# Row sums in one reduction, the row gate on GpSimd, and a quarter of the transfers begun by ScalarE

## The diff under test

It does five things. The two row sums of a unit become one reduction over both groups, which waits for both loads. `scaled_row_gate` goes from VectorE to GpSimd, ahead of the gate products, and GpSimd's `end_factor` moves between the two products. The 8 loads of the first group of a unit are begun by ScalarE, in pairs, behind two squares of unit t + 2, one square and one sigmoid of unit t - 1, and for unit t + 4 in turn t; SyncE keeps the loads of the second group and all stores. Transfers go in the order of bands 0, 4, 1, 5, 2, 6, 3, 7. ScalarE's `gates` moves ahead of the last evacuation of unit t - 1.

```diff
--- before.py
+++ after.py
@@ -159,6 +159,9 @@
             at = QUAD * (r // 2) + r % 2
             return slice(at, QUAD * (r // 2 + 1), 2)
 
+
+        ROW_ORDER = [r + half for r in range(RB // 2) for half in (0, RB // 2)]
+
         def later(n, first):
 
             return not isinstance(n, int) or n >= first
@@ -225,7 +228,7 @@
                         come = group(x_g, 2 * v + j)
                         if later(v, XS):
                             sp.wait_ge(final, 2 * (v - XS) + j + 1)
-                        for r in range(RB):
+                        for r in ROW_ORDER:
                             sp.dma_start(xt[row_partitions(r), vs, j], come[r]).then_inc(x_in[vs][j], 16)
 
                 def store(u, s, j):
@@ -233,12 +236,11 @@
                         g = 2 * (s % 2) + j
                         to = group(out_g, 2 * u + j)
                         sp.wait_ge(final, 2 * u + j + 1)
-                        for r in range(RB):
+                        for r in ROW_ORDER:
                             sp.dma_start(to[r], sp_buf[row_partitions(r), g]).then_inc(stored[g], 16)
 
                 store(t - 1, (q - 1) % XS, 0)
                 store(t - 1, (q - 1) % XS, 1)
-                load(t + XS - 1, (q + XS - 1) % XS, 0)
                 load(t + XS - 1, (q + XS - 1) % XS, 1)
 
             turns(sp, body)
@@ -266,12 +268,20 @@
                 nc.gpsimd.tensor_tensor(rstd2[:, g:g + 1], var2_e[:, g:g + 1], consts[:, 0:1],
                                         ALU.pow).then_inc(rstd2_done, 1)
 
+            def scaled_row_gate(u, s):
+
+                pool.wait_ge(gates_done, 4 * u + 4)
+                if later(u, 2):
+                    pool.wait_ge(gp_done, 2 * (u - 1))
+                nc.gpsimd.tensor_tensor(gate_hr[:, s % 2], gate_h[:, s % 2],
+                                        rstd[:, s, 0:2].unsqueeze(2).to_broadcast([P, 2, NB]),
+                                        ALU.mult).then_inc(ghr_done, 1)
+
             def gate_products(u, s, j):
 
                 d = s % 2
                 if j == 0:
                     pool.wait_ge(ghr_done, u + 1)
-                    pool.wait_ge(gates_done, 4 * u + 4)
                 if later(u, 2):
                     pool.wait_ge(conv_mm, 8 * (u - 2) + 4 * (j + 1))
                 nc.gpsimd.tensor_tensor(gated[:, d, j, 1:1 + NB, 1:1 + W],
@@ -303,12 +313,14 @@
                 b, sb_ = t - 1, (q - 1) % XS
                 c, sc = t + 2, (q + 2) % XS
                 if real(a):
+                    scaled_row_gate(a, sa)
                     gate_products(a, sa, 0)
+                if real(t):
+                    end_factor(t, q)
+                if real(a):
                     gate_products(a, sa, 1)
                 if real(b):
                     rstd2_power(b, sb_, 0)
-                if real(t):
-                    end_factor(t, q)
                 if real(b):
                     rstd2_power(b, sb_, 1)
                 if real(c) or real(a):
@@ -320,6 +332,22 @@
         def _(act):
             act.wait_ge(w_in, 16 * W_LOADS)
             act.wait_ge(w_pool, 6)
+
+            def first_group(v):
+
+                size = 2 * CG * PIX
+                at = v * size if isinstance(v, int) else act.snap(v * size)
+                first = x_g[0, 0]
+                return [bass.AP(tensor=first.tensor, offset=at + r * W, ap=[list(d) for d in first.ap])
+                        for r in range(RB)]
+
+            def load(v, vs, come, rows):
+
+                if real(v):
+                    if rows[0] == 0 and later(v, XS):
+                        act.wait_ge(final, 2 * (v - XS) + 1)
+                    for r in rows:
+                        act.dma_start(xt[row_partitions(r), vs, 0], come[r]).then_inc(x_in[vs][0], 16)
 
             def evacuate(u, s, n):
 
@@ -448,27 +476,33 @@
                 a, sa = t + 1, (q + 1) % XS
                 b, sb_ = t - 1, (q - 1) % XS
                 c, sc = t + 2, (q + 2) % XS
+                v, vs = t + XS - 2, (q + XS - 2) % XS
+                come = first_group(v) if real(v) else None
+                if real(a):
+                    gates(a, sa)
                 if real(b):
                     evacuate(b, sb_, 7)
-                if real(a):
-                    gates(a, sa)
                 if real(t):
                     channel_gate(t, q)
                 if real(c):
                     square1(c, sc, 0, loads(k, q, 2))
+                load(v, vs, come, (0, 4))
                 if real(t):
                     evacuate(t, q, 0)
                 if real(c):
                     square1(c, sc, 1, loads(k, q, 2))
+                load(v, vs, come, (1, 5))
                 if real(t):
                     evacuate(t, q, 1)
                 if real(b):
                     variance2(b, sb_, 0)
                     square2(b, sb_, 1)
+                load(v, vs, come, (2, 6))
                 if real(t):
                     evacuate(t, q, 2)
                 if real(b):
                     spatial_gate(b, sb_, 0)
+                load(v, vs, come, (3, 7))
                 if real(t):
                     evacuate(t, q, 3)
                     evacuate(t, q, 4)
@@ -566,16 +600,19 @@
                     dve.wait_ge(pos_mm, u)
                 nc.vector.tensor_tensor(fold4[:], fold8[:, :, 0:4], fold8[:, :, 4:8], ALU.add).then_inc(fold4_done, 1)
 
-            def row_sums(u, s, j, come):
-
-                dve.wait_ge(x_in[s][j], come)
+            def row_sums(u, s, come):
+
+                for j in range(2):
+                    dve.wait_ge(x_in[s][j], come)
                 if later(u, 2):
                     dve.wait_ge(pos_mm, u - 1)
-                nc.vector.tensor_reduce(sums[:, s % 2, j], xt[:, s, j], AX_X, ALU.add).then_inc(sums_done, 1)
+                nc.vector.tensor_reduce(sums[:, s % 2].rearrange("p j b -> p (j b)"),
+                                        xt[:, s].rearrange("p j b w -> p (j b) w"), AX_X,
+                                        ALU.add).then_inc(sums_done, 1)
 
             def totals(u, s):
 
-                dve.wait_ge(sums_done, 2 * u + 2)
+                dve.wait_ge(sums_done, u + 1)
                 if later(u, XS):
                     dve.wait_ge(ch_mm, u - XS + 1)
                 nc.vector.tensor_reduce(all_in[:, s, 2:4], sums[:, s % 2], AX_X, ALU.add).then_inc(tot_done, 1)
@@ -620,16 +657,6 @@
                     dve.wait_ge(final, 2 * (u - XS) + 2)
                 nc.vector.tensor_scalar(negm[:, s], norm_ps[:, 2:4], -1.0, None, ALU.mult).then_inc(negm_done, 1)
 
-            def scaled_row_gate(u, s):
-
-                dve.wait_ge(gates_done, 4 * u + 4)
-                dve.wait_ge(rstd_done, u + 1)
-                if later(u, 2):
-                    dve.wait_ge(gp_done, 2 * (u - 1))
-                nc.vector.tensor_tensor(gate_hr[:, s % 2], gate_h[:, s % 2],
-                                        rstd[:, s, 0:2].unsqueeze(2).to_broadcast([P, 2, NB]),
-                                        ALU.mult).then_inc(ghr_done, 1)
-
             def modulate(u, s, j):
 
                 dve.wait_ge(gp_done, 2 * u + j + 1)
@@ -643,11 +670,7 @@
                 c, sc = t + 2, (q + 2) % XS
                 e, se = t + 3, (q + 3) % XS
                 if real(e):
-                    row_sums(e, se, 0, loads(k, q, 3))
-                if real(a):
-                    scaled_row_gate(a, sa)
-                if real(e):
-                    row_sums(e, se, 1, loads(k, q, 3))
+                    row_sums(e, se, loads(k, q, 3))
                     totals(e, se)
                 if real(c):
                     channel_maxima(c, sc)
@@ -735,7 +758,7 @@
 
                 def positions():
                     if real(c):
-                        pe.wait_ge(sums_done, 2 * c + 2)
+                        pe.wait_ge(sums_done, c + 1)
                         pe.wait_ge(fold4_done, c + 1)
                         pe.wait_ge(negm_done, c + 1)
                         if later(c, 1):
```

## The computation

```python
x0 = x                                   # (8, 512, 128, 128) f32
gx = group_norm(x, G=32).reshape(256, 16, 128, 128)
gap, gmp = mean(gx, (2, 3)), max(gx, (2, 3))
channel_weight = sigmoid(gn1(conv1x1(concat([gap, gmp]), w_cc, b_cc)))
x_h, x_w = mean(gx, axis=3), mean(gx, axis=2)          # row and column means
hw = conv1x1(concat([x_h, x_w]), w_s1, b_s1)
pos_h = sigmoid(conv1x1(hw[:128], w_ph, b_ph))         # per channel and row
pos_w = sigmoid(conv1x1(hw[128:], w_pw, b_pw))         # per channel and column
sx = conv3x3(gx * pos_h * pos_w, w_s3) + b_s3          # 16 -> 16 channels
spatial_weight = sigmoid(gn2(sx))
out = x0 + gx * (channel_weight * spatial_weight)
```

## The kernel as it stood

| what | profile before |
|---|---|
| time of the profiled execution; its span | 3626.78 us; 3624.9 us |
| busy, share of the span: TensorE | 3379.0 us, 93% |
| VectorE | 3486.9 us, 96% |
| ScalarE | 2961.5 us, 82% |
| GpSimd | 1856.2 us, 51% |
| chain that ended last, by engine | SyncE's queue 62%, issue 20%, PE 8%, VectorE 4% |
| ScalarE idle before evacuations, waiting for stores of `sp_buf` | 220.6 us, 94 times |
| VectorE idle before `gate_x`, waiting for ScalarE's sigmoid | 57.2 us, 54 times |
| VectorE idle before `scaled_row_gate`, waiting for `gates` | 16.9 us, 16 times |
| GpSimd idle before the gate products, waiting for `scaled_row_gate` | 986.8 us, 127 times |
| transfers: loads and stores | 2,048 each, 128.0 KB |

### One profiled run, no edit

How to read it: one execution, slowest core, us unless ns; L and a number is a source line. 1 busy time by engine, 2 the same in 40 slices (tenths; PEclk the granted TensorE clock), 3 DMA queues, 4 the chain that set the end, 5 groups by cost and what they waited for, 6 DMA issues and landing times.

```text
span 3624.9 us, 139123 instructions
## 1 busy us (share of the span) xinstructions
PE 3379.0 (93%) x52244; PEld 1632.9 (45%) x52244; DVE 3486.9 (96%) x2253; ACT 2961.5 (82%) x6274; POOL 1856.2 (51%) x779
## 2 busy tenths in 40 slices
PE   2999999999999999999999999999999999999997
PEld 1444444444444444444444444444444444444443
DVE  8899999999999999999999999999999999999995
ACT  2788888888888888888878888888888888888886
POOL 2455554545555455555545555545555555555553
PEclk9999999999999999999999999999999999999998
DMA  5366666666666666666666666666666766666655
GB/s 141 90 157 154 149 158 153 159 151 158 153 160 152 154 159 150 160 150 157 153 154 150 162 151 152 157 151 159 151 158 151 159 151 155 153 150 158 161 133 102
DMA packets 1115266, 547.03 MB, mean 151 GB/s; under 512 B 65712, under 2 KB 1114544, under 8 KB 1114544
## 3 DMA queue, kind: packets, MB, share of 16 engines
q1 hardware_dynamic: 1114544, 537.33, 64.2%
HBM read 268.63 MB, written 268.44 MB: 148 GB/s over the span
## 4 chain that ended last, share of the span: by engine, by line
SPq 62%; issue 20%; PE 8%; DVE 4%; POOL 3%; ACT 2%; DMA 1%; POOLq 0%; ACTq 0%; DVEq 0%
SPq L237 32%; SPq L229 30%; PE conv_ps L689 5%; PE pos_ps L689 2%; POOL gated L277 2%; DVE sp_buf L545 1%; DVE fold L563 1%; ACT sp_buf L333 1%; POOL rstd L266 1%; DVE sums L574 1%; DVE sp_buf L555 1%; DMA out<-sp_buf 1%; ACT junk L397 0%; DVE mx L587 0%; DVE fold L567 0%
## 5 line engine op out<-in xcount | busy, mean ns | idle before, releaser
L689 PE MATMUL conv_ps<-gated,W_conv 64*32 64x512 f32 x49152 | 2849.2, 595 | 76.4 <-ACT sp_buf L333 42.0
L689 PEld LDWEIGHTS conv_ps<-gated,W_conv 64*32 64x32 f32 x49152 | 1168.7, 106 | 1571.1 <-issue 1501.3
L277 POOL TENSOR_TENSOR gated<-gate_w,gate_hr 128x2048 f32<-128x2048 f32 x256 | 919.5, 3614 | 994.8 <-DVE gate_hr L629 986.8
L333 ACT ACTIVATE sp_buf<-conv_ps,weights 128x512 f32<-128x512 f32 x1024 | 690.1, 675 | 411.2 <-DMA out<-sp_buf 220.6
L266 POOL TENSOR_TENSOR rstd<-var_e,consts 128x1 f32<-128x1 f32 x256 | 348.6, 1362 | 686.2 <-ACT var_e L370 686.2
L545 DVE SCALAR_TENSOR_TENSOR sp_buf<-xt,negm,sp_buf 128x2048 f32<-128x2048 f32 x256 | 600.2, 2345 | 57.8 <-ACT sp_buf L387 57.2
L555 DVE SCALAR_TENSOR_TENSOR sp_buf<-sp_buf,kfac,xt 128x2048 f32<-128x2048 f32 x256 | 602.1, 2352 | 9.0
L637 DVE SCALAR_TENSOR_TENSOR gated<-xt,negm,gated 128x2048 f32<-128x2048 f32 x256 | 596.2, 2369 | 7.4 <-POOL gated L277 7.4
L574 DVE TENSOR_REDUCE sums<-xt 128x16 f32<-128x2048 f32 x256 | 583.4, 2280 | 0.0
L587 DVE TENSOR_REDUCE mx<-xt 128x2 f32<-128x4096 f32 x128 | 564.4, 4409 | 0.0
L356 ACT ACTIVATE junk<-sp_buf,negm 128x2048 bf16<-128x2048 f32 x256 | 512.9, 2003 | 39.9 <-ACT share L349 39.0
(11 more groups left out here) (80 smaller groups left out, 1752.2 us busy)
## 6 DMA issues: line engine op xcount, KB each, us to landing
xt<-in_x SPq DMA_DIRECT2D x2048, 128.0 KB, 2.8
out<-sp_buf SPq DMA_DIRECT2D x2048, 128.0 KB, 2.5
weights<-in_by_channel SPq DMA_DIRECT2D x1, 116.5 KB, 2.1
S_chan<-in_same_channel SPq DMA_DIRECT2D x1, 64.0 KB, 1.9
masks<-in_row_masks SPq DMA_DIRECT2D x1, 12.0 KB, 2.0
```

What stands on the lines that cost most here:

```text
L277: nc.gpsimd.tensor_tensor(gated[:, d, j, 1:1 + NB, 1:1 + W], gate_w[:, d, j].unsqueeze(1).to_broadcast([P, NB, W]), gate_hr[:, d, j].unsqu ...
L333: nc.scalar.activation(sp_buf[:, g, k * BB:(k + 1) * BB], conv_ps[:, k], ACT.Identity, bias=V["b_s3"], accum_out=sums2).then_inc(evac, 1)
L689: return nc.tensor.matmul(ps, lhsT, rhs, start=start, stop=stop)
```

## On the chip

Change in run time: -2.7%.

The changed kernel takes 3526.06 us (median of five runs, 3524.46 to 3526.81) against 3622.36 us. The two medians give a ratio of 0.9734; taken over all fast runs it is 0.9728, 95% interval 0.9715 to 0.9741. That is 96 us less; 64 us less was forecast. The profiled execution took 3526.81 us, its span 3524.7 us.

The account below looks back on a forecast made before the run. VectorE was to become the bound: about 26.4 us of work and some 0.3 us idle make a 26.7 us turn against 27.19; 0.5 us times 128 units is 64 us off, 3558 us, with 3525 to 3630 us 8 times in 10.

Parts of the forecast that it names:

- VectorE's work in a turn: VectorE's operations per turn: 26.54 us busy in a turn of 27.19 us, to fall to about 26.4 us.
- SyncE's queue as a bound: SyncE's transfers: 8 of 32 leave, its turn falls to about 20 us at 0.83 us each, and it stops bounding.
- ScalarE hides the transfers that it begins: ScalarE's 8 transfers: a pair needs about 1.65 us of queue behind an operation of 1.99 us, expected hidden.
- The strongest slower way: Beginning transfers blocks ScalarE: 6.6 us more, a turn of 29.3 us, about 3890 us; chance of any slower time 0.16.
- the joined row sum: VectorE's row sums: 4.61 us with row gate, against 4.41 us for a like maximum, saving about 0.15 to 0.2 us.
- Idle time left on VectorE: VectorE between operations: some 0.3 us of idle time left in a turn of 26.7 us.
- The waits that were largely to go: ScalarE's evacuations waiting for stores, 220.6 us, and VectorE's late sigmoids, 57.2 us, should largely go.
- GpSimd takes the row gate without cost: Row gate moved to GpSimd: half idle, it takes the gate without cost; the gate's own waits, 16.9 us, go.

Follow-up runs that it names:

- run 16: Not a run label: the words say that 16 of 114 turns in the middle of the run last over 28 us in the kernel before.

## Looking back

### Why the size of the gain was forecast too small

**The main cause.** VectorE's work in a turn fell by 0.50 us, where the forecast had it fall by 0.14 us (26.54 to 26.4 us): with the row gate moved, GpSimd's products no longer made VectorE stand still. The other part of the gain, idle time of VectorE, came out as forecast, because SyncE's queue stopped holding turns up. So 96 us went, and 64 us had been forecast.

**Why both halves were needed.** Two resources filled a turn before, and the change took time from both. SyncE's queue began 32 transfers in a turn, at about 0.83 us each, nearly without a gap; VectorE was busy 97.6% of the middle of the run, and part of that was waiting for GpSimd. With the transfers alone changed the ratio is 0.9891 (about 39 us), with all but the transfers changed 0.9965 (about 13 us), and with both 0.9728 (about 98 us by the ratio, 96 us by the medians). The two parts alone add up to 1.4%, the whole gives 2.7%: the other 1.3% appear only when both go, because each resource, left as it was, holds the turn. The turns themselves show it. From one start of the maxima to the next, a turn that nothing holds up lasts 27.18 us before and with the transfers alone changed, and 26.69 us after and with all but the transfers changed: VectorE's work sets it. Of 114 turns in the middle of the run 16 last over 28 us before, 7 with the transfers alone, 29 with all but the transfers, and none after. So the long turns come mostly with SyncE's full queue; what makes the 7 is not shown.

**SyncE's queue as a bound: right.** The forecast read from the almost gapless queue that it would stop bounding with 24 transfers, begun in about 20 us. It did: beginning them took 21.5 us in the one turn read, the queue's waits for VectorE rose from 161.9 to 864.6 us, and its share of the chain fell from 62% to 4%. The Trainium skill, page DMA: Bandwidth & Descriptors, section Issuing engines are not separate DMA queues, says that beginning transfers on several engines saves only the time to initiate them, "which is usually small relative to the DMA itself". That it is only this time agrees with the trace: a load took no less time to land, 2.8 us before and 3.4 us after. That it is small does not help here: 32 beginnings in order took about 27 us, the whole turn.

**ScalarE hides the transfers that it begins: right.** The strongest slower way, each transfer blocking ScalarE for 0.83 us, did not happen. A pair took 1.34 us beside an operation of 2.00 us, ScalarE's busy time rose by only 7 us, and before evacuations (its copies out of PSUM) it idled only 4.5 us in the whole run without a wait that the profile shows. Not quite free: its queue has 3% of the chain that ended last.

**VectorE's work in a turn: this step failed.** The forecast multiplied VectorE's busy share of a 900 us stretch with one turn of 27.19 us, which gave 26.54 us of work, and let it fall to about 26.4 us by the joined row sum. Over 114 turns, from the start of the 10th maxima to that of the 124th, the third busy time of these rows is VectorE's, before and after:

```profile
250.59:3400.77 3150.18, 3000.63 (x46519) 1451.55 (x46508) 3080.05 (x1940) 2633.26 (x5582) 1651.56 (x685) 0.99 0.67 155
```

```profile
247.96:3300.62 3052.66, 2966.29 (x46488) 1420.57 (x46484) 3023.34 (x1711) 2639.87 (x5586) 1775.42 (x799) 0.99 0.68 160
```

Before, that is 27.02 us of work in a turn of 27.63 us, and after 26.52 us in a turn of 26.78 us. Of the 97.5 us between the two stretches 56.7 us are work and 40.8 us idle time; the forecast had 18 us of work (0.14 us in 128 turns) and 45 us of idle time. That the turn of 26.7 us in the forecast lies near the measured 26.78 us is luck: the work was taken too small at the start, since the row of 27.19 us was a turn that nothing held up and not the mean one, and its fall was taken too small as well.

From the start of the row sums to the start of the maxima 0.17 us went (4.88 us before, 4.71 us after). That agrees with the 0.15 to 0.2 us that the forecast gave to the joined row sum, but for the wrong reason: with two separate sums kept the kernel took 3530.03 us at a ratio of 0.9730, no different from the whole change, and of the 0.17 us the joining is 0.07 us and the row gate's slot between the sums 0.10 us. What the sum left out is the stretch behind: from the start of the maxima to that of the operation behind the modulations 9.41 us became 9.09 us. These 0.32 us, which the forecast put at nothing, are most of the 0.36 us by which it had the fall of the work too small.

**Where the 0.32 us came from.** Before, the row gate stood between VectorE's two row sums, so GpSimd's two products began late and the second ended half a microsecond after VectorE's maxima (1827.23 us against 1826.71 us in the one turn read). VectorE's next operation, a multiplication of 16 elements that reads two tensors, took 462 ns on average and in that turn ended with the product, at 1827.26 us. With the row gate on GpSimd the products begin earlier, and the same multiplication takes 193 ns. Two runs bear the cause out. With the row gate back on VectorE, but ahead of the row sums, the products were early too, the multiplication took 176 ns, and the kernel kept most of the gain (ratio 0.9756). With the second product made to begin beside VectorE's two-tensor operations, two modulations took 8.05 us instead of 4.62 us, all of the loss in the first of them, and the kernel 4144.99 us. So VectorE did not share with the product: it stood still for about as long as the product took. The Trainium skill, page SBUF — State Buffer, section Who interferes with whom, states such a rule: a VectorE instruction with two SBUF inputs contends with a GpSimd instruction that reads SBUF, and what they share is "an exclusive lock". The traces agree: 3.43 us were lost to a product of 3.61 us. They agree also with what the section says of an operation with one input, that it does not contend: the row sums and maxima took 4.41 us beside the products.

**Idle time left on VectorE: right in sum.** The forecast let it fall from 0.65 to 0.3 us a turn; over the 114 turns it fell from 0.61 to 0.26 us. The waits that were largely to go fell only by about half over the whole run: ScalarE's evacuations waited 120.4 us for stores (220.6 us before), and VectorE 30.1 us for late sigmoids (57.2 us before), though between 400 and 3100 us only 0.9 us (26.9 us before).

**GpSimd takes the row gate without cost: right for the time, not for GpSimd.** Its products rose from a mean of 3614 to 4590 ns, because the first now begins beside VectorE's last operation of a group and waits for its end (5.60 us instead of 3.61 us). Nothing waited for that: VectorE's idle time before modulations is 14.2 us in the run.

**What stays open.** The order of bands was changed together with ScalarE's loads, and the order of ScalarE's gates and GpSimd's `end_factor` together with the row gate; none of them was tried by itself. TensorE has 29% of the chain after the change, nearly as much as VectorE's 33%, and is busy 875.12 of 900 us; how soon it would hold the turn if VectorE had still less to do was not tried.

### What to carry to other kernels

When two resources both fill a turn, removing one shows only the distance to the other, and each half of a change looks small alone; price them together, and look for the second bound before dropping a change that brought 0.4%. A row of the timeline shows one turn and a stretch the mean of many: do not multiply the length of the one with a share of the other. A short operation that takes several times as long as its equals is a wait inside busy time, which no list of idle time shows: compare it with operations of the same size, then look at what the engine beside it ends at that moment. Before joining two operations to save a fixed cost, measure them back to back: here they overlapped already.

### What the runs showed of the hardware that was not expected

- VectorE's waiting for GpSimd stands in the trace as busy time: the 16-element multiplication had a median of 517 ns before and 176 ns after, with the same 4.4 us of idle time in front of it over the whole run. GpSimd's waiting for VectorE shows in the same way: a GpSimd product of 128 x 2 elements had a mean of 1866 ns before, when it began beside VectorE's modulation, and 191 ns after.
- Two row sums of 2.28 us each take 4.47 us back to back, so the second begins before the first is done, and one sum over both takes 4.41 us.
- Transfers begun by ScalarE run inside its own operation: 1.34 us for two, beside a square of 2.00 us that was no longer for it.
